# Adding the exponentials of four heads on GpSimd in one instruction per key tile

**Trace summary.** One profiled execution on the slowest core, in us unless ns is written; L12 is line 12 of the kernel. 1 busy time (PEld: TensorE's weight loads), 2 busy tenths in 40 slices (PEclk: granted clock), 3 DMA queues, 4 the chain that ended last, 5 costly groups with the idle time before them and its releaser, 6 DMA issues. The chain is left out here.

```text
span 2773.4 us, 32898 instructions
## 1 busy us (share of the span) xinstructions
PE 2474.9 (89%) x12128; PEld 1817.2 (66%) x12128; DVE 1380.0 (50%) x2060; ACT 1026.6 (37%) x1729; POOL 1061.1 (38%) x698
## 2 busy tenths in 40 slices
PE   4799899998999979999839999999998999999997
PEld 3455555555555645555428888788886888878886
DVE  4656666676666766656334332443333433343334
ACT  2255445544554545455413222222222222232122
POOL 2355556564656655665722221022220222221122
PEclk9799999999999999999969999999999999999999
DMA  6424225333253333432032110211102111030110
GB/s 171 108 61 90 60 60 133 69 72 81 68 124 69 76 75 68 105 89 51 7 138 87 52 37 16 97 52 52 52 1 98 52 52 52 1 129 20 52 52 23
DMA packets 209860, 190.62 MB, mean 69 GB/s; under 512 B 109984, under 2 KB 178080, under 8 KB 208288
## 3 DMA queue, kind: packets, MB, share of 16 engines
q1 hardware_dynamic: 209120, 186.89, 24.8%
q10 hardware_dynamic: 576, 1.57, 0.3%
HBM read 113.52 MB, written 36.96 MB: 54 GB/s over the span
## 5 line engine op out<-in xcount | busy, mean ns | idle before, releaser
L557 POOL TENSOR_TENSOR psum_acc<-psum_acc,PT 128x512 f32<-128x512 f32 x480 | 609.1, 1286 | 278.2 <-ACT PT L652 278.1
L652 ACT ACTIVATE PT<-bank 128x512 f32<-128x512 f32 x768 | 441.8, 597 | 541.0 <-PE bank L867 485.3
L1043 POOL TENSOR_TENSOR ws_lo<-raw,ws_hi 128x2304 fp32r<-128x2304 f32 x51 | 268.8, 5300 | 931.9 <-ACT ws_hi L1067 931.9
L734 DVE TENSOR_REDUCE nm<-bank 128x1 f32<-128x512 f32 x768 | 516.3, 688 | 168.7 <-PE bank L851 167.2
L1244 PE MATMUL bank<-hT_hi,ws_hi 128*128 128x512 f32 x1152 | 452.4, 393 | 5.7 <-issue 4.3
L1244 PE MATMUL bank<-hT_lo,ws_hi 128*128 128x512 f32 x1152 | 452.8, 393 | 0.0
L1244 PE MATMUL bank<-hT_hi,ws_lo 128*128 128x512 f32 x1152 | 452.7, 393 | 0.0
L851 PE MATMUL bank<-K,Q 128*128 128x512 f32 x768 | 336.2, 442 | 100.8 <-DVE nm L734 78.9
L1201 DVE TENSOR_TENSOR hid<-bank,hid 128x512 f32<-128x512 f32 x192 | 132.4, 690 | 535.6 <-PE bank L1244 535.6
L866 PE MATMUL bank<-Q,K 128*128 128x512 f32 x768 | 328.9, 428 | 32.3 <-DMA Q<-nmT 23.1
L851 PEld LDWEIGHTS bank<-K,Q 128*128 128x128 f32 x768 | 148.0, 193 | 257.3 <-DVE nm L734 199.1
(11 more groups left out here) (144 smaller groups left out, 3022.9 us busy)
## 6 DMA issues: line engine op xcount, KB each, us to landing
raw<-in_gate SPq DMA_DIRECT2D x17, 1152.0 KB, 5.3
raw<-in_up SPq DMA_DIRECT2D x17, 1152.0 KB, 5.6
raw<-in_down SPq DMA_DIRECT2D x17, 1152.0 KB, 5.7
Q<-staging SPq DMA_DIRECT2D x96, 128.0 KB, 2.5
spare<-g_dram SPq DMA_DIRECT2D x48, 256.0 KB, 4.3
g_dram<-spare SPq DMA_DIRECT2D x92, 128.0 KB
K<-staging SPq DMA_DIRECT2D x44, 256.0 KB, 4.1
acc<-x_mid SPq DMA_DIRECT2D x5, 1536.0 KB, 12.7
```

Of the source, the lines that this page charges most:

```text
L557: nc.gpsimd.tensor_tensor(psum_acc[:, j, :], slot(s[1] - 1) if kt == 1 else psum_acc[:, j, :], slot(s[1]), ALU.add).then_inc(sum_done, 1)
L652: nc.scalar.activation(PT[:, n % PT_BUFS, :], st_ps[n % ST_BANKS][:, :], ACT.Exp).then_inc(exp_done, 1)
L734: nc.vector.tensor_reduce(nm[:, i % 2, i // 2:i // 2 + 1], mx_ps[i % 2][:, :], AX.X, ALU.max, negate=True).then_inc(mx_done, 1)
L1043: nc.gpsimd.tensor_tensor(ws_lo[:, c, m, :], raw[:, m, :], ws_hi[:, c, m, :].bitcast(F32), ALU.subtract).then_inc(ws_ready, 1)
```

**Starting point.**

- median of 3 runs: 2777.2 us (2775.26 to 2781.03)
- profiled execution, its own time: 2775.62 us
- span in the profile: 2773.4 us
- mean granted TensorE clock: 0.965 of full speed
- TensorE matmul busy: 2474.9 us (89%)
- VectorE busy: 1380.0 us (50%)
- GpSimd busy: 1061.1 us (38%)
- ScalarE busy: 1026.6 us (37%)

**Computes.**

```python
q, k, v = heads(x @ Wq + bq), heads(x @ Wk + bk), heads(x @ Wv + bv)
attn = einsum('bqd,bkd->bqk', q, k) / sqrt(HD)
attn = attn + rel_bias_h + rel_bias_w
attn = softmax(attn, axis=-1)
out = einsum('bqk,bkd->bqd', attn, v) @ Wp + bp
...
t = t + experts(layernorm(t))
```

**Modification.** The four additions of a key tile become one over all four heads. It waits for the exponential of the last head, and raises `sum_done` by four at its end, so a wait for the sum of any head is then a wait for the whole. The waits of the other engines are the same text as before.

```diff
-                        for j in range(HG):
-                            gp.wait_ge(exp_done, HG * s[1] + j + 1 + ST_BANKS)
-                            if kt > 1:
-                                gp.wait_ge(sum_done, summed(u, kt - 1, j))
-                            elif j == 0:
-
-                                if u:
-                                    gp.wait_ge(misc_full, misc(("den", u - 1)))
-                            slot = lambda m: PT[:, (HG * m + j) % PT_BUFS, :]
-                            nc.gpsimd.tensor_tensor(psum_acc[:, j, :], slot(s[1] - 1) if kt == 1 else psum_acc[:, j, :], slot(s[1]),
-                                                    ALU.add).then_inc(sum_done, 1)
+                        gp.wait_ge(exp_done, HG * s[1] + HG + ST_BANKS)
+                        if kt > 1:
+                            gp.wait_ge(sum_done, summed(u, kt - 1, HG - 1))
+                        elif u:
+                            gp.wait_ge(misc_full, misc(("den", u - 1)))
+                        tiles_of_m = lambda m: PT[:, HG * m % PT_BUFS:HG * m % PT_BUFS + HG, :]
+                        nc.gpsimd.tensor_tensor(psum_acc[:, :, :], tiles_of_m(s[1] - 1) if kt == 1 else psum_acc[:, :, :], tiles_of_m(s[1]),
+                                                ALU.add).then_inc(sum_done, HG)
```

**Estimate beforehand.** TensorE was taken to set the pace, with GpSimd's sums beside that path. Terms: 0.1 to 0.3 us in each of 24 units and a few us in the last, about 4 us, giving 2781 us, range 2774 to 2799.

**Outcome.** Run time went up by 1.8%.

The changed kernel takes 2826.36 us (median of 4 runs, 2825.1 to 2833.99), against 2777.11 us before: slower by 1.81%, ratio 1.0181 with a 95% interval of 1.016 to 1.0202. That is 49 us, about 2 us in each unit, and above the top of the predicted range (2799 us).

What follows compares the result with a forecast made beforehand.

Steps and rivals of the forecast that it cites:

- the time saved on GpSimd lies off the path: GpSimd's sums lie beside TensorE's path; one 2048-column instruction takes about 4.7 us, 0.4 us less than four small ones.
- the merge is felt only through the later start and the later release of the sums: In each unit, what moves is the sum's start, after the fourth exponential; all four heads are free only at its end.
- after key tile 1 the exponentials move by about 4.4 us, but the three score banks just hold: Slot 8's exponential moves about 4.4 us, ending near 728.1; TensorE's slot 11 began at 728.94, so the scores just hold.
- the transposes of v shift by 0.3 us, for 0.1 to 0.3 us a unit and a few us in the last one: After key tile 1, ScalarE's queue shifts the copy of v and the transposes some 0.3 us; whole cost about 4 us.
- at the end of a unit the denominator has a margin of 0.2 us: Tiles 5 and 6 are summed by 714.5; the denominator's products began near 714.7, a margin of 0.2 us.
- the kernel is slower, 2805 us, if 2048 columns cost 5.1 us: Strongest way to slower: denominator 0.6 us late, transposes some 0.6 us, 1.2 us each unit; chance of slower overall 0.40.

**Why the prediction was wrong.**

The prediction was no change (2781 us, 2774 to 2799, with a chance of 0.40 for slower); the kernel got slower by 49 us, to 2826 us. The main cause is a step that the sum did not have. Attention runs in 24 units of 32 slots, one for each key tile and head. In each unit VectorE takes a minimum of two small tiles in SBUF (`nm_min`), from which the next unit's scores are prepared. It is issued while GpSimd adds key tile 5. Beside instructions of 512 columns the minimum took 0.33 to 0.62 us (376 ns on average); one of 2048 columns holds it until its end (2.7 to 3.7 us, 3538 ns on average). TensorE then waits 1.99 us, 43.7 us in 23 units. With that minimum written so that it reads one input, and all long sums kept, the kernel took 2782.4 us; the kernel before with the long sum at tile 5 alone took 2822.6 us. The kernel before, run beside these two, took 2775.7 us.

Point by point:

- That the time saved on GpSimd lies off the path: this held. A long sum took 4571 ns, where 4.7 us had been worked out from a line through two sizes, and GpSimd's 71 us less of busy time bought nothing.
- That the merge is felt only through the later start and the later release of the sums: this is the step that failed. It looked at ScalarE and TensorE and put the effect on VectorE at nothing without a reason; VectorE's minimum cost some 2.1 us in each of 23 units.
- That after key tile 1 the exponentials move by about 4.4 us, but the three score banks just hold: this held. ScalarE stood 4.33 us for the sum, and in most units slot 11 still came 6.9 us after slot 8, against 7.2 us before. In the changed kernel, ScalarE's exponentials (x3 are slots 5 to 7, then 8 to 10), then TensorE's scores of slots 8 and 11, and the transposes of v:

```profile
743.96 1.57 ACT L649 ACTIVATE PT<-bank 128x512 f32<-128x512 f32 x3
...
750.38 1.58 ACT L649 ACTIVATE PT<-bank 128x512 f32<-128x512 f32 x3 [4.33 <-POOL psum_acc L554]
...
744.61 0.49 PE L863 MATMUL bank<-Q,K 128*128 128x512 f32 x1 [0.44 <-ACT PT L649]
...
751.52 0.39 PE L863 MATMUL bank<-Q,K 128*128 128x512 f32 x1
752.68 0.63 PE L812 MATMUL bank<-ident,spare 128*128 128x128 f32 x4 [0.32 <-ACT spare L612]
```

- That the transposes of v shift by 0.3 us, for 0.1 to 0.3 us a unit and a few us in the last one: this held. The transposes wait 0.3 us in the 11 units that have them at this place, and in the others TensorE's wait there grew alike (in one of them from 0.58 to 0.91 us). In 20 units slots 8 to 11 grew by 0.16 us. With tile 1 put back to four instructions these units got 0.18 us shorter and the last one 4.7 us. What is left when the minimum is not held is seen in the run with the one-input minimum: 2782.4 us, 6.7 us above the kernel before.
- In three units slots 8 to 11 grew by 1.35 to 1.80 us, 4.6 us together, and there the sum missed a second hold. VectorE normalizes the next image beside the sum of tile 1, and TensorE waits for the maxima that VectorE takes right behind that. The four instructions took 5.43 us before and 6.76 us after the change, and 5.43 us again with tile 1 put back to four; no run takes this hold away by itself. Before and after:

```profile
328.52 5.43 DVE L713 TENSOR_SCALAR xt<-xt,mv,small 128x384 f32<-128x384 f32 x4 [1.42 <-POOL small L541]
...
336.26 6.76 DVE L710 TENSOR_SCALAR xt<-xt,mv,small 128x384 f32<-128x384 f32 x4 [1.42 <-POOL small L541]
```

- That at the end of a unit the denominator has a margin of 0.2 us: this held. With all long sums and the one-input minimum, its products begin 0.15 to 0.9 us after the last sum in nearly all units, mostly 0.3 us, and slots 0 to 3, in which they stand, are as long as before (5.61 and 5.64 us).
- That the kernel is slower, 2805 us, if 2048 columns cost 5.1 us: the right side for the wrong reason, as the instruction cost less than forecast, not more.

What failed is a step before the sum: only waits that the program writes were looked for. VectorE does not wait for GpSimd's sum by any semaphore, so the length of a GpSimd instruction seemed to matter to ScalarE and TensorE alone. There was a hint in the trace of before. The minimum that took 0.18 us in the preparation, ahead of the sums, took 0.33 to 0.62 us in the units, always beside one.

The Trainium skill, "SBUF — State Buffer", section "Who interferes with whom", states the rule: a VectorE instruction with two SBUF inputs contends with a GpSimd instruction that reads SBUF, since its second input comes through a read interface that the two engines share; the shared ports are an exclusive lock, and the order of issue decides which of the two is blocked. The traces agree: the two-input minimum, issued second, ended at 730.13 us, 0.03 us after the long sum, and the one-input form ran in 0.19 us in the midst of one.

A further effect had no price in the sum. After the 2 us wait TensorE's granted clock fell, and eight records of the value product took 1.94 us in place of 1.07 us. The stretches before, in, and after the wait in the changed kernel (us; busy time and count by engine; PEclk):

```profile
723.00:728.20 5.20, 5.20 (x30) 3.25 (x29) 4.22 (x5) 3.35 (x9) 2.66 (x1) 1.00 0.36 62
728.20:730.30 2.10, 0.11 (x3) 0.06 (x2) 1.93 (x1) 0.74 (x2) 1.93 (x2) 1.00 0.74 175
730.30:734.20 3.90, 3.90 (x14) 1.42 (x15) 0.28 (x1) 1.19 (x2) 3.90 (x1) 0.58 0.23 55
734.20:740.00 5.80, 5.80 (x36) 2.42 (x35) 0.00 (x0) 3.49 (x7) 0.61 (x1) 0.99 0.78 148
```

In these 3.9 us the mean granted clock is 0.58 of full speed, so most of the stretch is at the lower level, 1.2 GHz; in the kernel before it was 1.00 from 708 to 712 us, the same place. Slots 28 to 30 grew by 1.06 us, but slot 31 shrank by 1.0 us: TensorE used to wait there for the DMA of the maxima (23.1 us in all, 2.2 us after the change). The path to the next unit goes through that DMA, so the price of a unit is what the late minimum costs at its transpose, about 2.1 us, and the slow products filled a wait that was there anyway.

**What to carry to other kernels.**

Fewer and larger instructions on an engine off the path are no free saving: before they are merged, list what else has to get in between them, and that includes an engine that holds no semaphore with it, as VectorE beside GpSimd here. A small VectorE operation on two SBUF inputs, which TensorE waits for, should not be issued beside a long GpSimd instruction: shorten the GpSimd piece at that place, or write the small operation with one input. The runs show the second to work (44 us back), and the kernel before shows the first; moving the operation was not tried. Where an instruction's mean time rises with its shape unchanged (here from 376 to 3538 ns), ask what ran on the neighbouring engine at its start and at its end.

**What the runs showed of the hardware that was not expected.**

- A held VectorE instruction counts as busy. VectorE's busy time rose by 70 us, and 23 times (3538 - 376) ns of `nm_min` is 73 us; the two changes told below make up the rest, 7 us less and 4 us more. No wait before `nm_min` names GpSimd.
- Between back-to-back GpSimd instructions VectorE got its turn: `nm_min` took 0.33 us and ended just behind the first of five sums in a row of 1.25 us each.
- The hold is not bound to the merged form. The other VectorE operation of a unit with both inputs in SBUF, `on` times the denominator's inverse, got shorter with the change, from 996 to 692 ns on average: before, a GpSimd instruction was running beside 20 of the 24, and after the change 23 of the 24 meet none.
- Nor is it bound to two inputs. The normalization reads one tile and two values for each row. One such instruction took 474 ns beside no GpSimd work, 1.41 us beside sums of 512 columns, and up to 4.65 us beside one of 2048.
- 208.4 us of ScalarE's waits for the sums cost the kernel under 7 us, because TensorE had three banks to go on with. TensorE's own wait of 43.7 us cost about as much as it was long.
